# A fused attention and soft-mixture kernel: new step order, root guess on ScalarE, maximum subtracted by DMA

**Trace summary.** How to read it: one execution, slowest core, us unless ns; L and a number is a source line. 1 busy time by engine, 2 the same in 40 slices (tenths; PEclk the granted TensorE clock), 3 DMA queues, 4 the chain that set the end, 5 groups by cost and what they waited for, 6 DMA issues and landing times.

```text
span 185.2 us, 2884 instructions; the slowest of 8 cores (182.6 to 185.2 us)
## 1 busy us (share of the span) xinstructions
PE 171.8 (93%) x1040; PEld 123.2 (67%) x1040; DVE 148.6 (80%) x259; ACT 139.5 (75%) x151; POOL 14.4 (8%) x22
## 2 busy tenths in 40 slices
PE   6949949896899999999999999999999999999994
PEld 6928837675536557365766468667746767899793
DVE  1569999999979998789689985996994996996313
ACT  2133954799598899988999895899999899896300
POOL 4204830002202000000000000000000000000000
PEclk9996996999699999999999999999999999999999
DMA  7799300000000560000050000000006000000001
GB/s 139 154 390 218 64 4 0 0 0 0 0 4 2 184 271 0 4 0 0 4 216 11 0 4 0 0 0 0 2 4 227 0 0 4 0 2 4 0 0 57
DMA packets 5293, 9.09 MB, mean 49 GB/s; under 512 B 416, under 2 KB 3232, under 8 KB 4768
## 3 DMA queue, kind: packets, MB, share of 16 engines
q1 hardware_dynamic: 5136, 8.72, 16.2%
q10 hardware_dynamic: 144, 0.20, 0.3%
HBM read 8.65 MB, written 0.26 MB: 48 GB/s over the span
## 4 chain that ended last, share of the span: by engine, by line
PE 44%; DVE 29%; issue 11%; ACT 6%; DMA 5%; SPq 1%; POOLq 1%; ACTq 1%; POOL 1%; DVEq 0%
PE ring L257 9%; PE ring L258 8%; PE ring L259 8%; DVE acc L702 7%; PE pvb L357 6%; DMA W_sb<-x_rest 5%; DVE W_sb L618 3%; DVE stats L601 3%; PE ring L343 2%; PE ring L435 2%; ACT E L532 2%; DVE dx L624 2%; PE bank L376 2%; PE bank L389 2%; PE bank L377 1%
## 5 line engine op out<-in xcount | busy, mean ns | idle before, releaser
L532 ACT ACTIVATE E<-ring 128x1024 f32<-128x1024 f32 x56 | 56.6, 1025 | 10.2 <-PE ring L259 9.7
L702 DVE SCALAR_TENSOR_TENSOR acc<-E,acc 128x1024 f32<-128x1024 f32 x48 | 58.2, 1220 | 5.7 <-ACT E L532 3.6
L257 PE MATMUL ring<-phi_h,xT_h 128*128 128x512 f32 x112 | 47.2, 421 | 1.1 <-issue 0.9
L258 PE MATMUL ring<-phi_l,xT_h 128*128 128x512 f32 x112 | 44.3, 396 | 0.0
L259 PE MATMUL ring<-phi_h,xT_l 128*128 128x512 f32 x112 | 44.3, 396 | 0.0
L525 ACT ACTIVATE probs<-ring 128x1024 f32<-128x1024 f32 x32 | 31.3, 1026 | 1.6 <-PE ring L343 1.6
L257 PEld LDWEIGHTS ring<-phi_h,xT_h 128*128 128x128 f32 x112 | 21.3, 190 | 14.6 <-issue 4.4
L259 PEld LDWEIGHTS ring<-phi_h,xT_l 128*128 128x128 f32 x112 | 21.3, 190 | 4.8
L258 PEld LDWEIGHTS ring<-phi_l,xT_h 128*128 128x128 f32 x112 | 21.4, 191 | 3.5
L357 PE MATMUL pvb<-probs,V 128*32 128x512 f32 x128 | 17.0, 603 | 0.0
L435 PE MATMUL ring<-y,LT 128*128 128x129 f32 x96 | 13.2, 275 | 0.0
(11 more groups left out here) (124 smaller groups left out, 238.0 us busy)
## 6 DMA issues: line engine op xcount, KB each, us to landing
W_sb<-W SPq DMA_DIRECT2D x4, 1024.0 KB, 5.8
W_sb<-x_rest SPq DMA_DIRECT2D x7, 256.0 KB, 8.6
acc<-phi SPq DMA_DIRECT2D x4, 256.0 KB, 9.1
y<-b SPq DMA_DIRECT2D x4, 256.0 KB, 8.4
x<-x_own SPq DMA_DIRECT2D x1, 256.0 KB, 3.2
out<-x SPq DMA_DIRECT2D x4, 64.0 KB, 1.6
work<-wq_t ACTq DMA_DIRECT2D x1, 192.0 KB, 3.4
wp<-wp_t SPq DMA_DIRECT2D x1, 64.0 KB, 8.4
```

What stands on the lines that cost most here:

```text
L257: nc.tensor.matmul(dst, st_h, mv_h, start=True, stop=False)
L258: nc.tensor.matmul(dst, st_h, mv_l, start=False, stop=False)
L532: nc.scalar.activation(E[:, d % E_RING, :], src, ACT.Exp).then_inc(ring_read, 1)
L702: nc.vector.scalar_tensor_tensor(out=dst, in0=E[:, d % E_RING, :], scalar=MOST, in1=dst, op0=ALU.min, op1=ALU.add).then_inc(sum_out, 1)
```

**Old kernel.**

| what | value |
|---|---|
| time, median of 3 runs (lowest to highest) | 186.27 us (186.18 to 186.57) |
| the profiled execution: its time, its span | 186.94 us, 185.2 us |
| spans of the eight cores | 182.6 to 185.2 us |
| mean granted TensorE clock of the cores | 0.972 to 0.991 |
| busy: PE, PEld, DVE, ACT, POOL | 171.8, 123.2, 148.6, 139.5, 14.4 us |
| chain that ended last | PE 44%, DVE 29%, issue 11%, ACT 6%, DMA 5% |
| HBM read, written | 8.65 MB, 0.26 MB |

**Task.**

```python
# x: (8, 512, 128); core i gives out[i]; _layernorm, _rms_norm as usual
xn = _layernorm(x)
# attention, 16 heads of 8
qkv = (xn @ w_qkv.T).reshape(B, N, 3, H, D)          # q, k, v: (b, h, n, d)
q, k = _rms_norm(q), _rms_norm(k)
attn = softmax(einsum('bhnd,bhmd->bhnm', q, k) * D ** -0.5)
y = einsum('bhnm,bhmd->bhnd', attn, v)
Vn = v / maximum(norm(v), 1e-12)
y = y - sum(y * Vn, -1) * Vn
attention = y_heads_joined @ w_proj.T
# soft mixture of 64 experts with 32 slots each
logits   = einsum('bmd,dnp->bmnp', xn, phi)          # 2048 slots
dispatch = softmax(logits, axis=0)                   # over the 8 batch entries
combine  = softmax(logits.reshape(b, m, n * p), -1)
slots    = einsum('bmd,bmnp->bnpd', xn, dispatch)
y        = einsum('bnpd,nde->bnpe', slots, W) + b
out      = x + attention + einsum('bnpd,bmnp->bmd', y, combine)
```

**Modification.** The step order is another one. The statistics of the own tokens are taken two tiles at a time, with two power operations on GpSimd. TensorE runs 16 products ahead of the first step where it ran 22, and three more at each of five `warm` steps. The squares of the heads are taken by ScalarE, the reciprocal root starts from exp(-0.5 ln(.)) on ScalarE and gets one Newton round where it had three from an integer guess. ScalarE makes one exponential of the dispatch sum where it made two; VectorE copies it to the high part. The maximum is copied with its sign turned, and GpSimd issues four DMAs that add it to the logits, where VectorE subtracted it; the `sub` steps left in the text do nothing now.

```diff
-WARM_UP = 22
+WARM_UP, FILLERS = 16, 3
 PLAN_TEXT = """
-    stats0 wq norm0 phi0 phi1 xT0 qkv0 qkv1 qkv2 stats1 stats2 L0 phi2 stats3 norm1 phi3 stats4 qkv3 L1 rmsA L2 xT1
-    norm2 L3 values norm3 rmsB norm4 rmsC L4 split0 xT2 L5 L6 D0 L7 split1 D1 stackT0 own xT3 stats5 D2 stackT1 D3
-    stackT2 D4 D5 stackT3 norm5 stats6 xT4 xT5 A0 A1 D6 A2 A3 pv0 norm6 A4 stats7 squares D7 pv1 xT6 A5 norm7 A6
...
-    pv13 D44 low4 D45 pv14 D46 D47 low5 comb0 sub3 A30 A31 slots2 D48 D49 yT3 pv15 comb1 D50 Y3 D51 comb2 fin D52 y2
-    D53 D54 D55 AOT C0 C1 tail disp6 low6 C2 proj C3 disp7 low7 slots3 comb3 C4 y3 C5 C6 out C7
+    warm0 stats0 norm0 warm1 warm2 wq xT0 phi0 warm3 phi1 phi2 stats1 qkv0 qkv1 L0 qkv2 qkv3 L1 L2 stats2 sub0
+    phi3 stats3 norm1 norm2 sub1 stats4 rmsA L3 xT1 L4 rmsB xT2 L5 L6 values L7 rmsC D0 split0 split1 D1 norm3
+    norm4 stackT0 stackT1 D2 stackT2 stackT3 warm4 stats5 xT3 stats6 A0 A1 D3 norm5 xT4 D4 A2 A3 pv0 D5 A4 A5
+    pv1 D6 norm6 xT5 A6 A7 pv2 sub2 stats7 D7 A8 xT6 norm7 D8 A9 D9 D10 pv3 xT7 A10 A11 D11 yT0 D12 max1 D13 D14
...
+    max6 D33 max7 D34 D35 maxT pv9 low2 A22 A23 D36 D37 D38 A24 A25 pv10 pv11 disp3 low3 D39 maxB D40 D41 yT2
+    D42 D43 D44 D45 A26 disp4 A27 slots1 D46 D47 low4 D48 pv12 A28 A29 pv13 A30 A31 disp5 y1 pv14 D49 D50 Y2
+    low5 disp6 D51 D52 comb0 D53 slots2 D54 pv15 yT3 D55 Y3 comb1 tail low6 C0 y2 C1 disp7 low7 comb2 C2 comb3
+    slots3 fin C3 C4 y3 C5 AOT C6 proj out C7
 """
+            def keep_warm(step):                               # TensorE
+                k = sum(s in RING for s in PLAN[:PLAN.index(step)])
+                if k >= RING_SLOTS:
+                    pe.wait_ge(ring_read, k - RING_SLOTS + 1)
+                for n in range(FILLERS):
+                    nc.tensor.matmul(ring[:, k % RING_SLOTS, 0, 0:P], ident[:], ident[:], start=True, stop=True)
+            def head_squares():                                # ScalarE, at rmsA
+                nc.scalar.activation(flat..., qkv[:, :, 0:2 * C], ACT.Square).then_inc(squared_out, 1)
+            def rms_guess():                                   # ScalarE, at rmsB
+                nc.scalar.activation(rms[:], mean_sq[:], ACT.Ln, bias=rms_eps[:, 0:1], scale=1.0 / DH).then_inc(lnms_out, 1)
+                nc.scalar.activation(rms[:], rms[:], ACT.Exp, scale=-0.5).then_inc(guess_out, 1)
             def dispatch(i):                                   # ScalarE
                 nc.scalar.activation(part, part, ACT.Ln).then_inc(ln_out, 1)
-                nc.scalar.activation(disp_h[:, 2 * tp:2 * tp + 2, :], part, ACT.Exp, scale=-1.0).then_inc(disp_high, 1)
                 nc.scalar.activation(part, part, ACT.Exp, scale=-1.0).then_inc(disp_full, 1)
             def mean_squares():                                # VectorE
-                nc.vector.tensor_tensor(flat..., qk, qk, ALU.mult).then_inc(rms_out, 1)
                 nc.vector.tensor_reduce(mean_sq[:], flat..., axis=AX.X, op=ALU.add).then_inc(rms_out, 1)
-                nc.vector.tensor_scalar(mean_sq[:], mean_sq[:], 1.0 / DH, RMS_EPS, ALU.mult, ALU.add).then_inc(rms_out, 1)
             def newton():                                      # VectorE
-                for n in range(3):
...
+                nc.vector.tensor_scalar(half_sq[:], mean_sq[:], -0.5 / DH, -0.5 * RMS_EPS, ALU.mult, ALU.add).then_inc(rms_out, 1)
+                dve.wait_ge(guess_out, 1)
...
             def dispatch_low(i):                               # VectorE
+                nc.vector.tensor_copy(disp_h[:, t, :], acc[:, c % 2, t, :]).then_inc(disp_high, 1)
                 nc.vector.tensor_tensor(disp_l[:, c % 2, t, :], acc[:, c % 2, t, :], disp_h[:, t, :].bitcast(F32),
                                         ALU.subtract).then_inc(disp_low, 1)
-            def subtract_max(c):                               # VectorE
-                nc.vector.tensor_tensor(part, part, max_all.unsqueeze(1).to_broadcast([P, SUB, NT]), ALU.subtract).then_inc(shift_out, 1)
+            def subtract_max():                                # GpSimd, at maxB
+                read_done(gp, ("maxB", 0))
+                for c in range(CH):
+                    nc.gpsimd.dma_start(LT[:, c * SUB:(c + 1) * SUB, :], max_all.unsqueeze(1).to_broadcast([P, SUB, NT]),
+                                        accum_op=ALU.add).then_inc(shift_in[c], 16)
```

More of the change, by code:

```diff
@@ L39 @@
 SCALE = DH ** -0.5
-RSQRT_GUESS = float(0x5F3759DF)
-WARM_UP = 22
+WARM_UP, FILLERS = 16, 3
 ALIGN = 32
@@ L73 @@
 PLAN_TEXT = """
-    stats0 wq norm0 phi0 phi1 xT0 qkv0 qkv1 qkv2 stats1 stats2 L0 phi2 stats3 norm1 phi3 stats4 qkv3 L1 rmsA L2 xT1
-    norm2 L3 values norm3 rmsB norm4 rmsC L4 split0 xT2 L5 L6 D0 L7 split1 D1 stackT0 own xT3 stats5 D2 stackT1 D3
-    stackT2 D4 D5 stackT3 norm5 stats6 xT4 xT5 A0 A1 D6 A2 A3 pv0 norm6 A4 stats7 squares D7 pv1 xT6 A5 norm7 A6
[L77 to L80, removed]
-    pv13 D44 low4 D45 pv14 D46 D47 low5 comb0 sub3 A30 A31 slots2 D48 D49 yT3 pv15 comb1 D50 Y3 D51 comb2 fin D52 y2
-    D53 D54 D55 AOT C0 C1 tail disp6 low6 C2 proj C3 disp7 low7 slots3 comb3 C4 y3 C5 C6 out C7
+    warm0 stats0 norm0 warm1 warm2 wq xT0 phi0 warm3 phi1 phi2 stats1 qkv0 qkv1 L0 qkv2 qkv3 L1 L2 stats2 sub0
+    phi3 stats3 norm1 norm2 sub1 stats4 rmsA L3 xT1 L4 rmsB xT2 L5 L6 values L7 rmsC D0 split0 split1 D1 norm3
+    norm4 stackT0 stackT1 D2 stackT2 stackT3 warm4 stats5 xT3 stats6 A0 A1 D3 norm5 xT4 D4 A2 A3 pv0 D5 A4 A5
+    pv1 D6 norm6 xT5 A6 A7 pv2 sub2 stats7 D7 A8 xT6 norm7 D8 A9 D9 D10 pv3 xT7 A10 A11 D11 yT0 D12 max1 D13 D14
+    max2 D15 pv4 A12 max3 own A13 D16 D17 max4 D18 D19 D20 disp0 D21 D22 D23 pv5 A14 squares A15 pv6 Y0 D24 D25
+    low0 disp1 D26 low1 max5 D27 D28 pv7 yT1 A16 sub3 A17 slots0 disp2 D29 D30 D31 Y1 A18 A19 pv8 y0 A20 A21 D32
+    max6 D33 max7 D34 D35 maxT pv9 low2 A22 A23 D36 D37 D38 A24 A25 pv10 pv11 disp3 low3 D39 maxB D40 D41 yT2
+    D42 D43 D44 D45 A26 disp4 A27 slots1 D46 D47 low4 D48 pv12 A28 A29 pv13 A30 A31 disp5 y1 pv14 D49 D50 Y2
+    low5 disp6 D51 D52 comb0 D53 slots2 D54 pv15 yT3 D55 Y3 comb1 tail low6 C0 y2 C1 disp7 low7 comb2 C2 comb3
+    slots3 fin C3 C4 y3 C5 AOT C6 proj out C7
 """
@@ L159, in program @@
         mean_sq, rms, rms_step = sb("mean_sq", [P, P]), sb("rms", [P, P]), sb("rms_step", [P, P])
+        half_sq, rms_eps = sb("half_sq", [P, P]), sb("rms_eps", [P, 1])
         stackT = sb("stackT", [P, 2, NHG, NT], F16)
@@ L201, in program @@
         wq_out, rms_out, split_out = sem("wq_out"), sem("rms_out"), sem("split_out")
+        squared_out, lnms_out, guess_out = sem("squared_out"), sem("lnms_out"), sem("guess_out")
         sum_out, top_out, rmax_out, diag_out = sem("sum_out"), sem("top_out"), sem("rmax_out"), sem("diag_out")
@@ L207, in program @@
         scaled = sem("scaled")
-        V_out, vsq_out, shift_out = sem("V_out"), sem("vsq_out"), sem("shift_out")
+        V_out, vsq_out = sem("V_out"), sem("vsq_out")
+        shift_in = [sem(f"shift_in{c}") for c in range(CH)]
         V_in = qkv[:, :, 2 * C:3 * C].rearrange("p t (h d) -> p t h d", h=H)
@@ L444, in _ @@
                 name, n = step
+                if name == "warm":
+                    keep_warm(step)
                 if name == "xT":
@@ L507, in values @@
                 copy(V_v, V_in).then_inc(V_out, 1)
+            def head_squares():
+                read_done(act, ("qkv", TT - 1))
+                act.wait_ge(wq_out, 2)
+                flat = work[:].rearrange("p a t c -> p (a t c)")
+                nc.scalar.activation(flat.rearrange("p (t c) -> p t c", t=TT), qkv[:, :, 0:2 * C], ACT.Square).then_inc(squared_out, 1)
+            def rms_guess():
+                act.wait_ge(rms_out, 1)
+                act.wait_ge(consts, 6)
+                nc.scalar.activation(rms[:], mean_sq[:], ACT.Ln, bias=rms_eps[:, 0:1], scale=1.0 / DH).then_inc(lnms_out, 1)
+                act.wait_ge(lnms_out, 1)
+                nc.scalar.activation(rms[:], rms[:], ACT.Exp, scale=-0.5).then_inc(guess_out, 1)
             def stack_copy(step):
@@ L539, in dispatch @@
                 act.wait_ge(ln_out, i + 1)
-                if c > 0:
-                    act.wait_ge(bank_filled, BANKS["slots", c - 1] + 1)
-                nc.scalar.activation(disp_h[:, 2 * tp:2 * tp + 2, :], part, ACT.Exp, scale=-1.0).then_inc(disp_high, 1)
                 nc.scalar.activation(part, part, ACT.Exp, scale=-1.0).then_inc(disp_full, 1)
@@ L556, in combine_weights @@
             def combine_weights(c):
-                act.wait_ge(shift_out, c + 1)
+                act.wait_ge(shift_in[c], 16)
                 part = LT[:, c * SUB:(c + 1) * SUB, :]
@@ L572, in _ @@
                     values()
+                if name == "rmsA":
+                    head_squares()
+                if name == "rmsB":
+                    rms_guess()
                 if name == "stackT":
@@ L599, in token_stats @@
                 src = x_stage[:, n - 1] if n else x
+                if n == 0:
```

(62 more changed lines are left out.)

**Forecast.** TensorE was taken to bound the kernel from about 53 us to its end, so gains lay in front: 3.5 us idle time plus 2 us clock less 0.5 us gives 5 us, hence 181.3 us, range 177.0 to 186.0 us.

**Effect.** The edit saved 7.3% of the run time.

| what | before | after |
|---|---|---|
| time, median of 4 runs each (lowest to highest) | 186.23 us (185.84 to 186.57) | 172.69 us (172.44 to 173.07) |
| ratio, 95% interval | | 0.9275 (0.9250 to 0.9301) |
| spans of the eight cores | 182.6 to 185.2 us | 169.6 to 171.0 us |
| mean granted TensorE clock of the cores | 0.972 to 0.991 | 0.998 to 1.000 |
| busy: PE, PEld, DVE, ACT, POOL | 171.8, 123.2, 148.6, 139.5, 14.4 us | 165.4, 123.7, 140.3, 132.8, 19.6 us |

The account below looks back on a forecast made before the run.

Parts of the forecast that it names:

- waits for VectorE's differences: Two of the three TensorE idle waits between 10 and 50 us; all three together were put at 6.9 us.
- the clock that falls behind them: Granted clock of 0.83, 0.87 and 0.89 at 10 to 20, 20 to 30, 40 to 50 us, costing 4.1 us together.
- the lighter VectorE: In front, VectorE sheds the 1.2 us square and two of three Newton rounds; first cores' differences come before the root.
- half of the idle time and half of the clock loss: Between 10 and 50 us, 3.5 us of TensorE's idle time and 2 us of clock loss were expected back.
- 5 us were forecast for the front: Net gain ahead of about 53 us: 3.5 us idle time plus 2 us clock, less 0.5 us for later transposes.
- three of these five stretches: The windows 10 to 20, 20 to 30 and 40 to 50 us, with 6.9 us idle and 4.1 us clock loss.
- the three waits that the forecast named: TensorE's idle waits of 2.2, 2.4 and 2.4 us in front: two for VectorE's differences, one for ScalarE's first transposed tokens.
- ScalarE's first transposed tokens: One of TensorE's three idle waits in front, read as waiting for ScalarE to deliver these tokens.
- TensorE bounds the kernel from about 53 us on: From there to the end TensorE is full, so relieving VectorE (four 2.29 us subtractions) and ScalarE (exponentials) gains nothing directly.
- delay the first transposes by 0.5 us: At the start, nine fillers stand ahead of the first transposes, which may begin about 0.5 us later.
- the way to a slower kernel: Accumulating DMAs taking say 15 us each hold up the final combine, ending near 190 us; slower was given 0.18.

**Why the time fell by more than twice the forecast.**

**The main cause.** The new step order and the moved work act together. Two marks show it, points of the program at which TensorE has done the same products in either order, warm-up and fillers aside: the first transposes of the stacked heads, and the point at which the first 14 units of differences, the first 12 of attention scores and all transposes of tokens and heads are done. The changed kernel is at the second mark at 59.39 us, where the kernel before was there at 69.73 us, and needs 108.70 us from there to its last product, where that needed 112.73 us. So 10.3 us are won up to the mark and 4.0 us behind it. Up to the mark the two halves nearly add up: the moved work in the old order wins 3.8 us, the new order with the work left where it was 5.3 us. Behind the mark they need each other: the moved work alone wins 0.7 us there, the order alone loses 10.4 us. As whole kernels, the old order with the work moved took 182.81 us (ratio 0.979) and the new order with the work left where it was 192.14 us (ratio 1.028); multiplied, the two ratios give 1.006, and together they measured 0.9275. Put back singly, the root and the squares of the heads on VectorE cost 5.3 us, the subtraction 7.2 us, the second exponential 9.4 us (2.5 us of that lay ahead of the heads on one core alone, where loads came late).

**Where the forecast was right.** It said that the kernel loses time in front, in waits for VectorE's differences and in the clock that falls behind them, and that what is won in front reaches the end. That is so: the waits for the differences are gone, and with the root and the squares put back on VectorE the second stacked heads came 5.5 us late, the last product ended 5.2 us late, and the stretch behind the second mark took the same 108.70 us. It also named the lighter VectorE as a means: the heads come 3.65 us earlier in the old order with all the work moved, and 3.5 us later in the new one with root and squares put back.

**The first step that failed: that half of the idle time and half of the clock loss would come back.** There was no row behind the halves, and the size was wrong: 5 us were forecast for the front, 10.3 us came up to the second mark. From 10 to 60 us TensorE was idle for 8.3 us before and 1.2 us after, so 7.1 us went and not 3.5; 1.7 us of that is filler products, which count as busy. The clock, at 0.83, 0.87, 0.96, 0.89 and 0.93 in the five stretches of 10 us before, stood at 1.00 in all of them after; by the forecast's own count that is 5.2 us and not 2. (The two counts are rough: idle time at the low clock stands in both, and their sum, 12.3 us, is above the 10.3 us.) The forecast also counted three of these five stretches only. In the kernel before the clock fell behind each of the three waits that the forecast named, so with the wait its clock loss went too. Not every wait brings one: with the root put back on VectorE all cores waited 3.5 us for the split heads; one kept a clock of 1.00 and took 30.4 us from the first mark to the second, four had a mean of 0.66 from 30 to 40 us and took 32.4 to 32.5 us.

**One wait was misread.** The 2.2 us for "ScalarE's first transposed tokens" were in good part a wait for a load. In the kernel before, ScalarE stood for the second piece of `phi`, which the step order puts ahead of the copy of those tokens:

```profile
10.71 0.63 ACT L479 ACTIVATE phi_h<-acc 128x512 fp32r<-128x512 f32 x1 [1.50 <-DMA acc<-phi]
11.24 0.58 ACT L479 ACTIVATE xT_h<-bank 128x512 fp32r<-128x512 f32 x1
```

The new order puts the copy first, so a late `phi` no longer holds it up; the fillers fill the rest of the wait.

**The second step that failed: that TensorE bounds the kernel from about 53 us on, so that taking work from VectorE and ScalarE there buys nothing directly.** In the old order it nearly holds: all of that work together was worth 0.9 us behind the heads. In the new order it does not: without the moved subtraction 7.9 us, without the moved exponential 7.0 us were lost behind the heads. The forecast took a property of the old order for one of the kernel. With the subtraction put back, one operation of 2.28 us stood in VectorE's queue ahead of what TensorE waited for, and TensorE stopped for 3.2 us. Nor was TensorE at its full pace in the kernel before: behind the second mark its windows show a clock of 1.00 and 0.5 us of idle time in all, and yet the changed kernel does the same products there in 4.0 us less. In steps from the start of one product to that of the next, the products of the differences account for 2.6 us of this (61.7 to 59.1 us).

A trap lay in the reading itself. TensorE's busy time fell from 171.8 to 165.4 us although it ran 18 instructions more, so a window with 10.00 us busy was not a window at full pace; slower products count as busy. Weight loads, of which nearly the same number ran, were busy for 123.2 us before and 123.7 us after, 67% and then 72% of the span, and show the room. The Trainium skill, Perfetto Trace Analysis, section Identifying the Most-Contended Engine, says that the busy share of matmuls does not tell how near TensorE is to its limit, and names the busy share of weight loads instead; this trace agrees.

**The fillers** were forecast to hold the clock and to delay the first transposes by 0.5 us. The delay was 1.0 us on the slowest cores (9.10 to 10.08 us) and 0.5 us between the medians of the eight cores (8.8 and 9.3 us). Without the fillers the ratio was 0.929 with an interval of 0.917 to 0.941, which holds the 0.9275 with them, so their worth is not settled; in the profiled execution four of the eight cores lost clock (means of 0.988 to 0.990) and four kept it at 1.00, and on the slowest the heads came 1.8 us late.

**The accumulating DMAs**, named as the way to a slower kernel, were not one. They took 8.5 to 27.4 us each from issue to landing, against the 15 us and more that was feared, but overlapped: issued at 116 to 118 us, with 192 and 213 GB/s moved from 120 to 140 us, and the first exponential that needs their result ran at 140.6 us without a wait for them.

**What stays open.** Why the steps from product to product behind the second mark were longer in the kernel before was not traced to single instructions. Which part of the new order wins how much, and what the statistics in pairs are worth alone, was not tried.

**What to carry to other kernels.**

A new order and a lighter engine are one change: try them together before either is dropped, and read slack of an engine only for the order it was measured in. Where TensorE's clock falls behind a wait, add the slow products after it to the wait, as a loss that can come on top, and ask whether the whole wait goes. Before an engine is called full, compare the time that the same work takes at two points of both kernels, and not its busy share alone. When a second writer of a shared buffer is removed from one engine's queue, look at the wait that went with it, as that can be worth more than the instruction.

**What the runs showed of the hardware.**

- Waits of TensorE of 1.5 us and more were in most cases followed by products at half clock, but not in all: with two exponentials on ScalarE waits of 2.6 and 3.1 us left it at 1.00, and with the root on VectorE a wait of 3.5 us did so on one core of eight. At 1.2 GHz a product of 512 columns took a step of 0.43 us, at 2.4 GHz one of 0.23 us. In the kernel after, with no wait over 0.5 us behind the start, all ten-microsecond windows up to 170 us stood at 1.00.
- Four accumulating DMAs of 1 MB within SBUF, with a source repeated four times, moved some 200 GB/s together with the other traffic, and GpSimd was busy for 1.5 to 2.9 us with each issue.
- VectorE copied 128x1024 from float32 to the rounded type in 0.69 us, where ScalarE took 1.06 us for a second exponential into the same tile.
